# Another order of TensorE's work inside the slots of a fused attention and routing loop

**Profile.** One profiled execution on the slowest core, in us unless ns is written; L12 is line 12 of the kernel. 1 busy time (PEld: TensorE's weight loads), 2 busy tenths in 40 slices (PEclk: granted clock), 3 DMA queues, 4 the chain that ended last, 5 costly groups with the idle time before them and its releaser, 6 DMA issues.

```text
span 3653.8 us, 97707 instructions
## 1 busy us (share of the span) xinstructions
PE 3404.2 (93%) x34016; PEld 2918.9 (80%) x34016; DVE 2894.0 (79%) x10984; ACT 2671.1 (73%) x8160; POOL 2219.2 (61%) x4002
## 2 busy tenths in 40 slices
PE   4479999999999999999999999999996999999998
PEld 2259999999999999999999999999984666666665
DVE  4459999999999999999999999999994454544543
ACT  1048888888888888888888888888873555555554
POOL 1025666666666666666666666666664667666666
PEclk8689999999999999999999999999998999999999
DMA  6584112112112112112112112112102344434433
GB/s 210 206 290 127 37 44 49 38 42 50 37 40 53 38 39 53 38 39 54 38 38 54 38 38 55 37 37 55 25 16 57 64 68 71 68 65 66 67 55 39
DMA packets 275937, 231.50 MB, mean 63 GB/s; under 512 B 86281, under 2 KB 261818, under 8 KB 271866
## 3 DMA queue, kind: packets, MB, share of 16 engines
q1 hardware_dynamic: 180218, 185.84, 18.9%
q0 software_dynamic: 95232, 39.41, 7.4%
HBM read 151.57 MB, written 77.97 MB: 63 GB/s over the span
## 4 chain that ended last, share of the span: by engine, by line
PE 51%; DVE 33%; issue 7%; POOL 3%; ACT 3%; DMA 2%; SPq 1%; DVEq 0%; POOLq 0%; ACTq 0%
PE banks L532 13%; PE banks L640 8%; PE banks L735 6%; PE banks L596 6%; DVE PT L1009 5%; DVE L L1001 5%; DVE banks L987 4%; PE banks L578 4%; DVE L L998 3%; PE banks L604 3%; PE banks L624 2%; PE banks L617 2%; DVE OT L1168 2%; DVE OT L1171 2%; POOL out L1374 1%
## 5 line engine op out<-in xcount | busy, mean ns | idle before, releaser
L1286 POOL TENSOR_SCALAR P<-P,rinv,nreg 98x98 f32<-98x98 f32 (+1 forms) x1536 | 824.3, 545 | 680.6 <-DVE rinv L1026 674.4
L640 PE MATMUL banks<-wo,OT 128*98 128x192 f16 x6912 | 636.9, 247 | 20.6 <-DVE OT L1171 20.1
L842 ACT ACTIVATE P<-banks,nm 98x98 f32<-98x98 f32 (+1 forms) x1536 | 569.9, 378 | 115.1 <-DVE nm L987 114.3
L1374 POOL DMA_INDIRECT out<-stream,desti x256 | 484.8, 1894 | 260.3 <-ACT stream L923 184.4
L596 PE MATMUL banks<-XT,L 128*98 128x98 f16 (+1 forms) x7680 | 627.6, 229 | 1.6 <-DVE L L1001 1.1
L823 ACT ACTIVATE L<-xT,q 128x196 f16<-128x196 f32 x1536 | 617.7, 452 | 9.3
L640 PEld LDWEIGHTS banks<-wo,OT 128*98 128x98 f16 x6912 | 583.5, 124 | 35.0 <-DVE OT L1171 34.8
L532 PE MATMUL banks<-zT,w13t 128*128 128x490 f16 x2560 | 566.7, 370 | 12.6 <-DVE w2t L969 11.6
L578 PE MATMUL banks<-wtok,X 96*98 96x192 f32 x2048 | 544.6, 375 | 0.7 <-DVE hbuf L1070 0.7
L596 PEld LDWEIGHTS banks<-XT,L 128*98 128x98 f16 x7680 | 518.0, 126 | 2.7 <-DVE L L1001 2.6
L532 PEld LDWEIGHTS banks<-zT,w13t 128*128 128x128 f16 x2560 | 242.9, 97 | 249.9 <-issue 15.3
(11 more groups left out here) (198 smaller groups left out, 6556.1 us busy)
## 6 DMA issues: line engine op xcount, KB each, us to landing
X<-x SPq DMA_DIRECT2D x384, 189.0 KB, 4.0
stream<-L_attn_wte SPq DMA_DIRECT2D x28, 1344.0 KB, 8.0
BUF<-empty SPq DMA_DIRECT2D x64, 375.2 KB
rows<-BUF SPq DMA_DIRECT2D x64, 294.0 KB
out<-hout SPq DMA_DIRECT2D x64, 147.0 KB
r<-L_ffn_w SPq DMA_DIRECT2D x64, 96.0 KB, 2.1
rows<-BUF SPq DMA_DIRECT2D x64, 81.2 KB
BUF<-zrow,sloti POOLq DMA_INDIRECT x256, 2.6
```

Source lines behind the costliest of these rows:

```text
L640: mm = pe.matmul(o, OT[:, p, op, k, R * half:R * half + R], wo[:, wp, 3 * q + k, :], start=(q == 0 and half == 0 and k == 0 and (op, wp) = ...
L842: sc.activation(P[:, h % 4, cols], banks[0:R, h % 2, cols], ACT.Exp, bias=nm[:, h % 2, half:half + 1], scale=-1.0, accum_out=sums[:, h % 4 ...
L1286: po.tensor_scalar(P[:, h % 4, cols], P[:, h % 4, cols], rinv[:, h % 4, half:half + 1], nreg[:, half:half + 1], ALU.mult, ALU.mult).then_i ...
L1374: po.indirect_dma_start(res, bass.IndirectOffsetOnAxis(ap=desti[0:size, pc, m, :], axis=0), yout[0:size, pc, m, :], None, bounds_check=N - ...
```

**Old kernel.**

- median time: 3659.09 us
- the profiled execution's own time: 3655.57 us
- its span in the trace: 3653.8 us
- its mean granted TensorE clock: 0.977
- TensorE (PE) matmuls busy: 3404.2 us, 93%
- VectorE (DVE) busy: 2894.0 us, 79%
- ScalarE (ACT) busy: 2671.1 us, 73%
- GpSimd (POOL) busy: 2219.2 us, 61%
- chain that ended last: PE 51%, DVE 33%, issue 7%, POOL 3%, ACT 3%, DMA 2%

**Computes.**

```python
h = tok(x, W, b)                               # patches @ W.T + b
h = h + attn(layernorm(h), ln_w, W_qk, W_o, wte)
h = h + ffn(layernorm(h), gate_w, w13, w2, norm_w)
# attn: Q = xn * W_qk[h];  softmax(causal(Q Q^T / sqrt(192)));  out = attn @ (xn - mean(wte))
#       out / position, all heads side by side, @ W_o.T
# ffn:  top 2 of 8 experts by x @ gate_w.T, capacity-limited, in order of tokens;
#       each expert: buf + (silu(g) * u) @ w2.T, with g, u = rms(2 buf) * norm_w @ w13.T
```

**Patch.** In slot s of a step, TensorE's calls were in this order: transposes of probabilities, value matmuls, scores, transposes of the normalised tokens (s = 9), projection (odd s), token matmuls, expert counts (s = 5), transposes of the routed rows (s = 10), gate (s = 0). Now the transposes of the routed rows are in slot 11, directly behind its scores, and in every slot the projection comes behind the token matmuls. All operands, buffers, semaphores and the other engines' programs stay as they are.

```diff
@@ def step(at, nxt, main, prev, prev2): of pe, in the loop over s
                         mm.then_inc(xtp_done, 1)
-                    q = (s - 7) // 2
-                    if s % 2 and (main if q >= 0 else prev):
-                        project(at.shift(q // PAIRS), q % PAIRS)
-                    if nxt and s < 4:
-                        tok(at.shift(1), s)
-                    if nxt and s > 4 and not (isinstance(at.t, int) and at.t + 2 >= IMAGES):
-                        tok(at.shift(2), s)
-                    if prev2 and s == 5:
-
-                        a = at.shift(-2)
-                        pe.wait_ge(both_done, a.t + 1)
...
-                    if prev and s == 10:
+                    if prev and s == 11:
                         a = at.shift(-1)
                         pe.wait_ge(xf_done, 2 * (a.t + 1))
                         if nxt:
@@
                         mm.then_inc(ftp_done, 1)
+                    if nxt and s < 4:
+                        tok(at.shift(1), s)
+                    if nxt and s > 4 and not (isinstance(at.t, int) and at.t + 2 >= IMAGES):
+                        tok(at.shift(2), s)
+                    q = (s - 7) // 2
+                    if s % 2 and (main if q >= 0 else prev):
+                        project(at.shift(q // PAIRS), q % PAIRS)
+                    if prev2 and s == 5:
+
+                        a = at.shift(-2)
+                        pe.wait_ge(both_done, a.t + 1)
...
```

More of the change, by code:

```diff
@@ L697, in step @@
                         mm.then_inc(ftp_done, 1)
+                    if nxt and s < 4:
[8 more added lines that the diff above has]
+                        pe.wait_ge(both_done, a.t + 1)
+                        pe.matmul(pSTG[0:R, CU:CU + 8], before[:], both[:, 0, :], start=True, stop=True)
+                        pe.matmul(pSTG[0:R, CU + 8:CU + 16], before[:], both[:, 1, :], start=True, stop=False)
+                        pe.matmul(pSTG[0:R, CU + 8:CU + 16], ones16[:], both[:, 0, :], start=False, stop=True)
+                        pe.matmul(pSTG[0:R, CU + 16:CU + 24], ones16[:], both[:, 0, :], start=True, stop=False)
+                        pe.matmul(pSTG[0:R, CU + 16:CU + 24], ones16[:], both[:, 1, :], start=False, stop=True).then_inc(cu_done, 1)
                     if prev2 and s == 0:
```

**Effect.** The edit saved 1.6% of the run time.

The kernel after took 3601.36 us (median of 4 runs, 3599.28 to 3604.22), beside 3658.63 us for the kernel before (4 runs, 3657.60 to 3659.46). The ratio is 0.9844, with a 95% interval of 0.9827 to 0.9861: 57 us less.

What follows compares the result with a forecast made beforehand. TensorE sets the pace, busy 38.24 of an image's 39.24 us, with VectorE close behind at 36.95. Keeping 0.84 of 1.0 us over some 62 images saves 52 us: 3659 - 52 = 3607, predicted as 3608 us, range 3596 to 3634.

Steps and rivals of the forecast that it cites:

- The routed transposes' wait would be covered: Slot 10: TensorE's 0.52 us wait an image for the staging bank, covered by slot 11's transposes and scores, about 0.9 us.
- The detour over ScalarE: Slot 3's token matmuls go first, ScalarE's 0.92 us wait vanishes, and VectorE comes about 0.6 us earlier into slots 4 and 5.
- the third wait, for PT: TensorE's wait for VectorE ahead of a transpose, 0.22 us an image; PT would be there in time.
- The projection's own wait (for OT), covered by the token matmuls: TensorE's 0.26 us wait an image ahead of a projection, covered because the projection now follows the token matmuls.
- VectorE would limit what is kept: VectorE hardly idles from slot 5 to slot 2, so 0.84 of TensorE's 1.0 us an image was expected kept.
- three idle times: TensorE's waits for VectorE, once an image each: 0.52 us for XT, 0.26 for OT, 0.22 for PT.
- all of it: The case that TensorE's whole 1.0 us an image is kept, which would give 3597 us.
- The way to a slower kernel: Later projections hold up VectorE's residual sum in slot 6, costing 0.3 us an image: 3678 us; slower by over 0.2%: chance 0.03.

**Why the prediction was right.**

**The outcome and its cause.** Forecast were 3608 us, in 3596 to 3634, and a faster kernel; the change took the time from 3658.6 to 3601.4 us. The main cause is the token matmuls of slot 3, which the change puts ahead of that slot's projection: ScalarE waited 0.92 us an image for them before it could align later patches, VectorE then 0.63 us for ScalarE, and TensorE for VectorE at the start of slot 5 and ahead of its projection. With the projection moved in slot 3 alone the kernel took 3622.8 us beside 3655.0 for the one before, 32 us less. With the projection left ahead of the token matmuls everywhere, but the last token matmul done in slot 2, and the routed transposes moved, it took 3598.3 us, 57 us less, as the whole change. The second cause is the move of the routed transposes to slot 11, which alone took the kernel to 3632.1 us, 24 us less. Together they are the whole.

**Why the two add up.** In the kernel before, the chain that ended last closes once an image and holds both places: TensorE from the routed transposes of slot 10 to the token matmuls of slot 3 (15.91 us), ScalarE's aligning of patches and its part of L, the scaled queries (1.05 us), VectorE from its part of L in slot 4 to XT, the low part of the transposed tokens, in slot 10 (22.27 us), and then the routed transposes again: 39.23 us, the period. TensorE's own waits for PT (the transposed probabilities) and for OT (the transposed output of a pair of heads) fall where VectorE carries this chain, and are not on it.

**The routed transposes' wait would be covered: right.** Behind the transposes and scores of slot 11 they never wait for the staging bank. Alone, this move took the period of one image from 39.23 to 38.85 us, and keeps 0.38 us.

**The detour over ScalarE: right, and stronger than it was given credit for.** The prediction used it only to explain why the third wait, for PT, would vanish. It carries the whole share of the projection's move, 32 us: the complement, with the projection behind the token matmuls in every odd slot but 3 and the routed transposes moved, took 3631.2 us, no better than the routed transposes alone.

**The projection's own wait (for OT), covered by the token matmuls: the step that failed.** It was counted as 0.26 us an image gained. With slot 3's projection and the routed transposes moved already, moving the other projections too shortens slot 5 from 4.10 to 3.78 us (from one slot's first transpose to the next's), but slot 8 grows from 3.24 to 3.54. There the transposes now wait for GpSimd's normalised probabilities. In the kernel after, the timeline shows the end of slot 8 (PEld is TensorE's weight load):

```profile
1524.80 0.69 POOL L1299 TENSOR_TENSOR pw<-pw,halfneg 98x2 f32<-98x2 f32 x1
...
1525.19 0.97 PE L578 MATMUL banks<-wtok,X 96*98 96x192 f32 x4
...
1525.78 1.14 POOL L1286 TENSOR_SCALAR P<-P,rinv,nreg 98x98 f32<-98x98 f32 x2
...
1526.25 0.26 PEld L604 LDWEIGHTS banks<-id,P 98*98 98x98 f32 x3 [0.33 <-POOL P L1286]
1526.28 0.43 PE L604 MATMUL banks<-id,P 98*98 98x98 f32 x3
```

Over the whole loop GpSimd waits most for VectorE's reciprocals, but not here: from 1522.84 to 1525.80 us it works, with no wait listed in between, on seven small operations of a normalisation (pw, L1293 to L1300), which VectorE's variances (mv) released, and only then turns to the probabilities. With slot 3 and the routed transposes alone, which leaves the projection's wait uncovered at 0.33 us, the kernel took 3601.8 us: the same as with it covered.

**VectorE would limit what is kept: right in kind, wrong in the arithmetic.** The prediction added up three idle times to 1.0 us and kept 0.84. The idle times understate the delays. Ahead of the routed transposes the profile of before names 0.52 us idle:

```profile
1521.87 0.61 PE L578 MATMUL banks<-wtok,X 96*98 96x192 f32 x2
1523.00 0.36 PE L693 MATMUL banks<-id,xf 98*128 98x98 f32 x2 [0.52 <-DVE XT L1092]
```

The starts are 1.13 us apart and would be 0.44 apart without a wait, so TensorE lost 0.69 us. In the same way the wait for PT, named 0.22 us, made slot 4 0.38 us longer, and the one for OT, named 0.25, cost 0.42 (the projection starts 1.33 us after slot 5's first transpose, and 0.91 us after it where nothing holds it up). The three cost 1.49 us an image, of which 0.87 to 0.89 were kept. So it is luck that the forecast of 52 us came so near the measured 57, by two errors that offset each other: the waits were half as long again as counted, and the share kept was 0.6 and not 0.84. The figure of 3597 us for "all of it" was no bound for the same reason.

**What kept the rest.** What the order of TensorE gave at one place came back at another, each time in front of the transposes of probabilities: 0.29 us at the end of slot 8, for GpSimd as shown above, and 0.22 us ahead of slot 11 and 0.08 us ahead of slot 0, where no idle time is named on the matmuls. These two are waits for VectorE. Its PT ends at 1532.49 us and again at 1535.76, and the transposes start 0.14 us after each:

```profile
1532.02 0.47 DVE L1009 TENSOR_TENSOR PT<-banks,PT 98x294 f16<-98x294 f32 x1
...
1532.63 0.43 PE L604 MATMUL banks<-id,P 98*98 98x98 f32 x3
```

From these rows the kernel after has a new loop of one period. VectorE works from its OT at the start of slot 5 (1512.77) to that PT at the end of slot 11 (1535.76) without an idle stretch of more than 0.06 us. TensorE goes on from slot 0's transposes (1535.90) to the value matmuls of slot 4, and ScalarE's and then VectorE's OT follow at 1550.41 and 1551.16, 38.39 us after the start. The chain on the page gives more of this to TensorE, because it does not see waits for which no idle time is named. So VectorE's work in slots 5 to 11, 23 us, and TensorE's in slots 0 to 4 would hold the period near 38.35 us. Three orders of TensorE with periods of 38.34 to 38.36 us agree: the whole change, the one with the projection moved in slot 3 alone, and the one with the tokens done in slot 2. No run here made this work shorter, so it is argued and not shown.

**The way to a slower kernel did not come.** Projections that end over a microsecond later were to hold up VectorE's residual sum in slot 6, for 3678 us. Slot 6 took 3.26 us before and after, and the profile lists no wait of VectorE for the projection.

**What to carry to other kernels.**

When engines run in lockstep over a software pipeline, ask of each call not only what it waits for but who waits for it: a short call (two token passes, 0.44 us) behind a long one (a projection, 1.5 us) held up a chain of three engines, and letting it go first gave 32 us of 3655. Of the waits that TensorE itself showed, covering the one for XT gave 24 us and covering the one for OT nothing: the first lay on the loop that set the period, the second did not. A wait on the busiest engine can be the last link of a loop that passes through an engine with much idle time; the wait to remove is the first link, here on an engine that was busy 73% of the span. And try an order slot by slot: one slot out of six carried the whole effect of the projection's move.

**What the runs showed of the hardware.**

**Idle time in front of a matmul is less than the delay.** The rows for TensorE give each matmul a duration that overlaps the next one, and the ends of these durations are modelled in the profile: 18 projection matmuls of 247 ns mean each start within 1.5 us, about 83 ns apart. Idle time counts from the end of that overlap. A row of ten score matmuls lasts 0.81 us and the next row starts 0.65 us after it, a row of two token matmuls 0.61 and 0.44 us; so the overlap is 0.16 to 0.17 us, and just so much shorter was a stall named than it was (0.52 for 0.69, 0.22 for 0.38, 0.25 for 0.42). The 0.21 us ahead of slot 11 in the kernel with the routed transposes alone was not named on the matmul at all. The kernel with the projection moved everywhere but in slot 3 and the routed transposes moved shows TensorE's matmuls busy for 990.0 of 1000 us, the one with the routed transposes alone for 986.5, at the same time (3631 and 3632 us): the busy share rose and nothing was gained.
The Trainium skill, "TensorE: Matmul & The Clock Gate", section "Single matmul latency", gives (398 + N)/2.4 ns for one matmul alone, an estimate of 246 ns for N = 192, and its part "What happens when you issue a matmul" says that the drain of one overlaps the fill of the next. The rows' spacing of 83 ns agrees with the overlap; their 247 ns rest on modelled ends and test nothing.

**The clock played no part.** The granted clock was 1.00 in the period before and in that after, the higher of its two levels (2.4 GHz), and 0.977 over the whole profiled execution of each.
